# Routed expert rows loaded turned by transposing transfers, the middle stage woven, the combination summed on TensorE

### What is the reference?

```python
x = x + attention(layernorm(x), ctx, ctx, boxes, ...)        # 16 heads, 128 batches of 64 tokens
xf = layernorm(x).reshape(-1, 128)
scores = sigmoid(xf @ gate_w + bias)                          # 8 experts
top_scores, top_idx = top_k(scores, 2)
top_scores = top_scores / (sum(top_scores) + 1e-6)
up = einsum('th,ehi->tei', xf, up_w) + up_b                   # 128 -> 512, for each expert
eo = einsum('tei,eih->teh', gelu(up), down_w) + down_b        # 512 -> 128
combined = sum of the two chosen eo * 0.1, weighted by top_scores
shared = (gelu(xf @ sw_up + sb_up) @ sw_down + sb_down) * 0.1
out = shared + combined
out = out / (max(abs(out), -1) + 1e-6)
return x + out
```

### What was edited?

The statistics of the second layernorm are computed for groups 0 to 7 by DVE in the last attention tile and behind it, and for groups 8 to 15 between the turnings of groups 4 to 7. In the middle block ACT writes normed rows to a buffer of their own; ACT and DVE split them into bf16 halves that lie side by side in the 512 bytes of the row that is scattered. The norming and turning of groups 8 to 15 and the two last routings are spread between the steps of the shared expert. Every second high part of the shared hidden layer is a DVE copy instead of a second Gelu on ACT. In the routed block SyncE issues a transposing transfer of 256 rows of 256 two-byte numbers from the table, straight to the parts that PE reads, and a small transfer for the row numbers; the turning on PE and the split on ACT and DVE are gone. A load of a buffer now waits for that buffer's stores. In the combination PE adds the shared result and the two scaled results in PSUM by three matmuls of fp32 with the identity, and DVE reads the sum from PSUM.

```diff
+EARLY = 8
...
+            def x2_statistics(c):
+                dve.wait_ge(x2_s, (c + 1) * Q)
+                for q in range(Q):
+                    ins = dve.bn_stats(w["x2_bn"][:, c * Q + q, :], x2[:, c * Q + q, :])
+                ins.then_inc(x2_stats, 1)
...
+                if last:
+                    x2_statistics(0)
+                    x2_statistics(1)
+                    x2_mean(0)
...
+            for c in range(2, EARLY):
+                x2_statistics(c)
+                x2_mean(c - 1)
+            x2_mean(EARLY - 1)
...
-        xr, xT = sb("e_rows", [P, WAYS, U, ROW]), sb("e_T", [P, 2, 2, U * P], BF16)
+        xT = sb("e_T", [P, WAYS, 2, U * P], BF16)
         hid, hidp = sb("e_hidden", [P, 2, FB, U * P]), sb("e_hidden_parts", [P, 4, 2, FB, U * P], BF16)
         y, idn = sb("e_y", [P, WAYS, U, P]), sb("e_numbers", [P, WAYS, U], I32)
-        ps = c.enter_context(nc.psum_tensor("e_psum", [P, 2, BANK], F32))
...
-                sp.dma_start(xr[:, q, :, :], unit_rows(slots, bass.ds(r, U * P))).then_inc(ld[q], 16)
+                rows = bass.ds(r, U * P)
+                sp.dma_start(idn[:, q, :].unsqueeze(2), slots[rows, P:P + 1].bitcast(I32).rearrange("(k p) n -> p k n", p=P),
+                             allow_slow_non_contiguous=True).then_inc(id_ld[q], 16)
+                sp.dma_start_transpose(xT[:, q, :, :], slots[rows, 0:P].bitcast(BF16)).then_inc(ld[q], 16)
...
+                    sp.wait_ge(up_s, t + 1)
+                    sp.wait_ge(y_st[q], 16 * U * (i + 1))
                     load(t + WAYS, q)
...
-            def x_parts(t, q, i):
-                u = q % 2
-                dve.wait_ge(ld[q], 16 * (i + 1))
-                if not (isinstance(t, int) and t < WAYS):
-                    dve.wait_ge(y_st[q], 16 * U * i)
-                dve.tensor_copy(idn[:, q, :], xr[:, q, :, P].bitcast(I32)).then_inc(id_s, 1)
-                dve.wait_ge(xh_s, t + 1)
-                dve.tensor_tensor(xT[:, u, 1, :], ps[:, u, 0:U * P], xT[:, u, 0, :], ALU.subtract).then_inc(xl_s, 1)
...
-                act.activation(xT[:, u, 0, :], ps[:, u, 0:U * P], ACT.Copy).then_inc(xh_s, 1)
...
-                for k in range(U):
-                    mm = pe.transpose(ps[:, u, k * P:(k + 1) * P], xr[:, q, k, 0:P], w["ident"][:, :])
...
+                pe.wait_ge(ld[q], 16 * (i + 1))
                 if not (isinstance(t, int) and t < 2):
                     pe.wait_ge(gl_s, t - 1)
                 for j in range(FB):
-                    pe.matmul(ph[:, u, j, :], part(0, e, j * P, P), xT[:, u, 0, :], start=True, stop=False)
-                    pe.matmul(ph[:, u, j, :], part(0, e, j * P, P), xT[:, u, 1, :], start=False, stop=False)
-                    mm = pe.matmul(ph[:, u, j, :], part(1, e, j * P, P), xT[:, u, 0, :], start=False, stop=True)
+                    pe.matmul(ph[:, u, j, :], part(0, e, j * P, P), xT[:, q, 0, :], start=True, stop=False)
+                    pe.matmul(ph[:, u, j, :], part(0, e, j * P, P), xT[:, q, 1, :], start=False, stop=False)
+                    mm = pe.matmul(ph[:, u, j, :], part(1, e, j * P, P), xT[:, q, 0, :], start=False, stop=True)
...
+    R, RX = 8, 12
+    WITH = {0: (8, 9), 1: (10, 11), 3: (12,), 4: (13, 14), 5: (15,)}
+    CHOICE = {2: 4, 6: 5}
...
+        row, normed = sb("m_rows", [P, R, Q, 2, ROW]), sb("m_rows_normed", [P, NR, Q, P])
+        xT, xnT = sb("m_xT", [P, 2, Q * P]), sb("m_xT_parts", [P, RX, 2, Q * P], BF16)
...
+        def row_part(c, n):
+            return row[:, c % R, :, 0, n * P // 2:(n + 1) * P // 2].bitcast(BF16)
...
+            def rows_low(c):
+                dve.wait_ge(rh_s, c + 1)
+                dve.tensor_tensor(row_part(c, 1), normed[:, c % NR, :, :], row_part(c, 0), ALU.subtract).then_inc(rl_s, 1)
...
+            def hidden_parts(c, j):
+                i = c * FB + j
+                dve.wait_ge(gl_s, i + 1)
+                if j % 2:
+                    if c:
+                        dve.wait_ge(dn_s, (c - 1) * FB + j + 1)
+                    dve.tensor_copy(hidp[:, j, 0, :], hid[:, j % 2, :]).then_inc(hd_s, 1)
+                    dve.wait_ge(hd_s, i // 2 + 1)
+                else:
+                    dve.wait_ge(gh_s, i // 2 + 1)
+                dve.tensor_tensor(hidp[:, j, 1, :], hid[:, j % 2, :], hidp[:, j, 0, :], ALU.subtract).then_inc(lo_s, 1)
...
+                others = WITH.get(c, ())
+                k = CHOICE.get(c)
+                if k:
+                    logits_biased(k)
+                for g in others:
+                    number_rows(g)
                 if c < E:
                     expert_low(c)
-                hidden_low(c)
+                if k:
+                    choose(k, 0)
+                hidden_parts(c, 0)
+                if k:
+                    choose(k, 1)
+                    mark(k)
+                hidden_parts(c, 1)
+                for g in others[0:1]:
+                    rows_low(g)
+                    turned_low(g)
+                hidden_parts(c, 2)
+                for g in others[1:2]:
+                    rows_low(g)
+                    turned_low(g)
+                if k:
+                    place(k)
+                hidden_parts(c, 3)
...
+            for k in range(3):
+                norm_and_route(k)
+            for c in range(4, EARLY):
+                number_rows(c)
+                rows_low(c)
+                turned_low(c)
+                for n_ in range(2):
+                    g = EARLY + 2 * (c - 4) + n_
+                    statistics(g)
+                    if g > EARLY:
+                        means(g - 1)
+            means(C - 1)
+            inverse_variance()
+            choice(3)
+            shift_of()
             expert_low(E)
-            for c in range(0, 4):
+            for c in range(C):
                 shared(c)
-            norm_and_route(4)
-            for c in range(4, 8):
-                shared(c)
-            norm_and_route(5)
-            table()
-            for c in range(8, C):
-                shared(c)
+                if c == 7:
+                    table()
...
+                if c >= NR:
+                    act.wait_ge(xT_s, c - NR + 1)
+                    act.wait_ge(rl_s, c - NR + 1)
+                for q in range(Q):
+                    t = c * Q + q
+                    ins = act.activation(normed[:, c % NR, q, :], x2[:, t, :], ACT.Identity, bias=shift[:, t:t + 1], scale=rs[:, t:t + 1])
+                ins.then_inc(rn_s, 1)
...
+                act.activation(row_part(c, 0), normed[:, c % NR, :, :], ACT.Copy).then_inc(rh_s, 1)
+
+            def rows_again(c):
+                act.wait_ge(rl_s, c + 1)
                 act.activation(row[:, c % R, :, 1, 0:P], row[:, c % R, :, 0, 0:P], ACT.Copy).then_inc(rc_s, 1)
...
+                gelu(c, 0)
+                for g in others[0:1]:
+                    normed_rows(g)
+                gelu(c, 1)
+                for g in others[0:1]:
+                    turned_out(g)
+                for g in others[1:2]:
+                    normed_rows(g)
+                gelu(c, 2)
+                for g in others[1:2]:
+                    turned_out(g)
+                gelu(c, 3)
...
+                    if j == 1:
+                        for g in others[0:1]:
+                            turn(g)
+                    if j == 2:
+                        for g in others[0:1]:
+                            logits(g)
+                        for g in others[1:2]:
+                            turn(g)
+                    if j == 3:
+                        for g in others[1:2]:
+                            logits(g)
+                if c in CHOICE:
+                    ranks(CHOICE[c])
...
+        @block.tensor
+        def _(pe):
+            def body(c, v, i, first, last):
+                own = acc[:, v, :, :].rearrange("p q n -> p (q n)")
+                if not (isinstance(c, int) and c < W):
+                    pe.wait_ge(fin, c - W + 1)
+                pe.matmul(own, w["ident"][:, :], w["shared"][:, at(c, Q), :].rearrange("p q n -> p (q n)"), start=True, stop=False)
+                pe.wait_ge(first_s, c + 1)
+                pe.matmul(own, w["ident"][:, :], part[:, v, 0, :, :].rearrange("p q n -> p (q n)"), start=False, stop=False)
+                pe.wait_ge(second_s, c + 1)
+                pe.matmul(own, w["ident"][:, :], part[:, v, 1, :, :].rearrange("p q n -> p (q n)"), start=False, stop=True).then_inc(both_s, 1)
+
+            run_tiles(pe, C, W, body)
...
-                dve.wait_ge(first_s, c + 1)
-                dve.tensor_tensor(acc[:, u, :, :], part[:, v, 0, :, :], w["shared"][:, at(c, Q), :], ALU.add).then_inc(sum_s, 1)
-                dve.wait_ge(second_s, c + 1)
-                dve.wait_ge(sum_s, c + 1)
-                dve.tensor_tensor(acc[:, u, :, :], acc[:, u, :, :], part[:, v, 1, :, :], ALU.add).then_inc(both_s, 1)
                 dve.wait_ge(both_s, c + 1)
```

(105 more changed lines are left out.)

105 lines of the change are left out of this document (43 added, 62 removed).

### What does the profiler show before the change?

One profiled execution on the slowest core, in us unless ns is written; L12 is line 12 of the kernel. 1 busy time (PEld: TensorE's weight loads), 2 busy tenths in 40 slices (PEclk: granted clock), 3 DMA queues, 4 the chain that ended last, 5 costly groups with the idle time before them and its releaser, 6 DMA issues. The chain is left out here.

```text
span 1272.5 us, 50221 instructions
## 1 busy us (share of the span) xinstructions
PE 1045.3 (82%) x18070; PEld 858.7 (67%) x18087; DVE 1015.9 (80%) x1952; ACT 861.9 (68%) x1608; POOL 696.5 (55%) x964
## 2 busy tenths in 40 slices
PE   2389999999999999999999945377697999999400
PEld 2368788878887878787878834255476888888300
DVE  6678898988888888898988745657566888888498
ACT  5467777777777777777777656397595556556273
POOL 3445555555656565655555426756671777777500
PEclk9589999999999999999999975588698999999855
DMA  3411111111111111111111052111222323332174
GB/s 106 159 47 33 35 32 33 32 34 30 34 30 34 30 34 30 34 30 34 30 34 28 16 158 67 47 34 35 74 64 66 87 83 88 85 86 68 55 216 135
DMA packets 96086, 75.91 MB, mean 60 GB/s; under 512 B 15875, under 2 KB 89604, under 8 KB 95636
## 3 DMA queue, kind: packets, MB, share of 16 engines
q1 hardware_dynamic: 87316, 58.18, 16.7%
q0 software_dynamic: 8704, 16.87, 4.3%
HBM read 47.77 MB, written 28.26 MB: 60 GB/s over the span
## 5 line engine op out<-in xcount | busy, mean ns | idle before, releaser
L300 POOL TENSOR_TENSOR logits<-logits,inverse_sums 128x512 f32<-128x512 f32 x128 | 136.2, 1085 | 183.1 <-DVE inverse_sums L516 183.1
L566 ACT ACTIVATE mapped_values<-ring_psum 128x512 f32<-128x512 f32 x256 | 152.8, 597 | 105.7 <-PE ring_psum L672 96.1
L856 POOL DMA_INDIRECT results_dram<-e_y,e_numbers x144 | 169.6, 1178 | 73.5 <-DVE e_y L827 50.0
L672 PE MATMUL ring_psum<-value_map_parts,ctxT_parts 128*64 128x512 bf16 x1536 | 178.4, 382 | 0.0
L1067 POOL DMA_INDIRECT slots_dram<-m_rows,rows_to_fill x128 | 132.3, 1034 | 77.8 <-issue 36.0
L400 DVE TENSOR_TENSOR keys_and_queries<-ring_psum,bias_cols 128x512 f32<-128x512 f32 x256 | 166.6, 684 | 7.6 <-PE ring_psum L658 7.6
L882 ACT ACTIVATE e_hidden<-e_up_psum,up_biases 128x256 f32<-128x256 f32 x288 | 112.8, 474 | 79.2 <-PE e_up_psum L920 69.7
L672 PEld LDWEIGHTS ring_psum<-value_map_parts,ctxT_parts 128*64 128x64 bf16 x1536 | 89.5, 111 | 65.1 <-issue 2.2
L493 DVE TENSOR_REDUCE row_maximum<-scores_and_gates_psum 128x8 f32<-128x512 f32 x128 | 82.5, 686 | 55.2 <-PE scores_and_gates_psum L686 55.2
L726 PE MATMUL out_psum<-mapped_values,probs_turned_sb 128*64 128x128 f32 x2048 | 125.9, 276 | 0.7 <-ACT probs_turned_sb L561 0.7
L726 PEld LDWEIGHTS out_psum<-mapped_values,probs_turned_sb 128*64 128x64 f32 x2048 | 110.5, 137 | 11.8 <-issue 10.8
(11 more groups left out here) (217 smaller groups left out, 3026.3 us busy)
## 6 DMA issues: line engine op xcount, KB each, us to landing
e_rows<-slots_dram SPq DMA_DIRECT2D x72, 129.0 KB, 2.1
c_results<-results_dram SPq DMA_DIRECT2D x16, 512.0 KB, 3.9
gate_sides_tile<-gate_sides_dram SPq DMA_DIRECT2D x256, 18.8 KB, 1.6
x_tile<-in_x SPq DMA_DIRECT2D x64, 64.0 KB, 1.8
ctxT_tile<-in_ctxT SPq DMA_DIRECT2D x64, 64.0 KB, 2.0
key_centres<-key_table_dram SPq DMA_DIRECT2D x64, 64.0 KB, 3.9
x_again<-in_x SPq DMA_DIRECT2D x64, 64.0 KB, 1.8
out<-c_out SPq DMA_DIRECT2D x16, 256.0 KB, 2.4
```

The source lines that it names most:

```text
L300: pool.tensor_tensor(z[:, u, heads, :], z[:, u, heads, :], inv[:, u, heads].unsqueeze(2).to_broadcast([P, HP, S]), ALU.mult).then_inc(p_s, 1)
L566: act.activation(vp[:, n // 2, n % 2 * K4:(n % 2 + 1) * K4, :], ring[n % 3][:, :, :], ACT.Copy).then_inc(ve_s, 1)
L672: mm = pe.matmul(out, cT[:, u, cpart, toks], bmap[:, bpart, e * HP * P + n % 2 * BANK:e * HP * P + (n % 2 + 1) * BANK], start=(k == 0), st ...
L856: pool.indirect_dma_start(results, bass.IndirectOffsetOnAxis(idn[:, q, k:k + 1], 0), y[:, q, k, :], None, bounds_check=2 * T * P - 1, oob_ ...
```

### What were the times without the change?

| | |
|---|---|
| median of 3 runs | 1273.61 us (1272.89 to 1274.44) |
| profiled execution, its own time | 1274.53 us |
| its span in the trace | 1272.5 us |
| mean granted TensorE clock | 0.906 of full speed |
| PE / DVE / ACT / POOL busy | 1045.3 / 1015.9 / 861.9 / 696.5 us |
| middle block, about | 735 to 962 us of the span |
| routed block, about | 962 to 1200 us |
| combination block, about | 1200 us to the end |
| granted clock, 980 to 1180 us | 1.00 |
| granted clock, 1200 to 1272 us | 0.50, PE idle |

### What was expected?

It took GpSimd's scatters to bound the middle block, PE then GpSimd's stores the routed block, DVE the combination: 1273.6 - 24 - 8 - 8 + 4 = 1237.6 us. Predicted 1238 us, between 1216 and 1272 in 8 of 10 cases.

### Did it help?

The kernel now needs 3.7% less time.

The kernel after takes 1226.83 us (median of 4 runs, 1225.69 to 1228.2), the kernel before 1273.6 us: a ratio of 0.9633 (95% interval 0.9616 to 0.965), 46.8 us less. The span of the profiled execution is 1224.0 us instead of 1272.5.

What follows compares the result with a forecast made beforehand.

Steps and rivals of the forecast that it cites:

- 24 us from the middle block: Middle block: GpSimd's 128 scatters pace it; weaving brings late destinations and row numbers forward, gaining 24 of 41.1 us.
- 8 from the routed block: Routed block: PE's turning (29.2 us) and DVE's low part (29.7 us) vanish, GpSimd becomes the next bound; 8 us gained.
- 8 from the combination: Combination: DVE is the chain at 3.87 us a group; both adds go to PE, 8 us gained.
- 4 for statistics moved into the attention block: End of attention: the statistics moved there cost 4 us.
- the 41.1 us of waits: Middle block: GpSimd's waits among its scatters, 26.7 us for destinations and 14.4 us for row numbers that DVE writes late.
- The 193 us counted as its bound: Routed block: GpSimd's 144 stores, 169.6 us busy plus 23.5 us of issue, in a block lasting about 215 us.
- at most 21 us: Combination: upper limit of the gain from moving both adds of 16 groups from DVE to PE; 8 us was taken.
- The way to a slower kernel: Routed block: a 256-row transposing transfer holds the queue 4 us, 72 units take 288 instead of 215 us; time about 1319 us.
- eight buffers hide the transfer's latency: Routed block: the transposing transfer, without a row to price it, must only keep up with one unit per 2.9 us.

### Why was the prediction right on the time and wrong on what limits the blocks?

The prediction gave 1238 us with a range of 1216 to 1272; 1226.83 us was measured. The direction and the range held. Its sum was 24 us from the middle block, 8 from the routed block, 8 from the combination, less 4 for statistics moved into the attention block. By the traces the middle gave 17.0 us, the routed block 17.1, the combination 16.1, and the end of attention lost 1.7. That the sum came near is in part luck: the 24 us were booked for a step that is worth nothing, and without them it would have been 1261.6 us; the gain of moving the statistics, which the prediction did not have, and twice the expected gain in the two other blocks took their place.

In short, three things made the time: the statistics moved ahead of the middle block, the turning chain taken out of the routed block, and two additions taken off VectorE in the combination.

**The main cause in the middle block was the statistics, which the prediction booked as a cost.** It said that GpSimd's scatters pace the block and that the weaving of the late routings into the shared expert would bring them forward. This step failed. Of the 41.1 us of waits that it took its share from, 13.8 lie ahead of the first scatter and were no matter of the late groups. With the weaving undone (the late groups normed and routed after whole blocks of the shared expert again) the kernel took 1225.45 us, as fast as the woven one, though the last scatter came 8.1 us later (939.1 against 931.0 us): the last shared result, at 946.3 us, still came behind it. The trace of before already showed the same order, last scatter at 953.7 us and last shared result at 961.4 us; a wait of GpSimd inside a stretch is worth nothing if its last scatter does not end the stretch. What did shorten the block was its start. With the statistics of the layernorm put back in their old place, and all else as in the kernel after, it took 1248.14 us, 21.3 us more; that run also returned four loads of ACT's tables, which come with this order. Before, DVE made the statistics of eight groups from 803.78 us on, between the fourth routing and the low part of the shared weights (814.00 us), and PE waited 14.0 us for those weights. Now half of the statistics stand in DVE's idle time at the end of attention, where they cost 1.7 us and not 4, and half between the turnings. The shared expert's first matmul starts 800.1 - 744.2 = 55.9 us behind the last attention result instead of 815.8 - 742.5 = 73.3 us: 17.4 us, the block's whole gain. Of these, 7.2 us are won by the end of the fourth routing (798.2 - 744.2 against 803.7 - 742.5) and 10.2 us behind it.

**Routed block: the right mechanism, half the size.** The prediction said that PE, busy nearly throughout, loses the turning, and that GpSimd then becomes the limit at once, so it took 8 us. The first half holds: with the whole chain of turning put back on unused data the stretch from first to last unit result was 214.9 us, against 215.3 before and 199.4 after. With the turns alone put back on PE it was 208.3 us, 8.9 more; with the two DVE operations alone 200.9, which is inside the spread of kernels with an unchanged block (199.4 to 201.2 us). The rest returned only with the whole chain, its ACT part and its waits. The second half failed: with no scatter of GpSimd in the block the stretch was 201.8 us, no shorter. GpSimd was busy 156.9 us with 42.3 us of issue, 199.2 us in all, and looked full, yet removing its work gained nothing. The 193 us counted as its bound would in any case have allowed 22 us and not 8. PE, busy 19 of every 20 us, is one limit now; the queue of the transposing loads has come up beside it, at 2.81 us a unit like the block itself, without a wait of its own between 965 and 1160 us.

**Combination: the right mechanism, half the size.** The two adds, 0.61 and 0.70 us of DVE per group, went to PE; alone in the kernel before, the new combination gave 15.9 us (1257.45 against 1273.32 us). The additions did not get faster, three on PE take 2.57 us and two on DVE took 1.31, but they left the engine that was the chain: a group takes 2.57 us instead of 3.87. From the first to the last reduction that is 39.2 us instead of 57.2, 18.0 less. A slow start takes back 1.9: the first reduction comes 8.9 us after the first load instead of 7.0, as the first matmuls follow each other at up to 1.9 us instead of 0.86. The prediction took 8 of at most 21 us because of PSUM reads, transfers and the clock; only the clock cost something, and less than allowed: the reduction took 690 ns from PSUM and 686 from SBUF, the transfers went from two thirds to 0.85 of the DMA engines without setting the pace, and the granted clock, 0.50 from 1170 to 1180 us, was 0.99 from 1180 to 1216 us with PE busy throughout.

**The way to a slower kernel did not occur, but it was near.** It needed a transposing transfer to hold its queue for 4 us instead of under 2.9. Two of the first loads, which wait for nothing, show the queue's pace outside the loop (kernel after; start, us):

```profile
953.82 0.39 SPq L833 DMA_DIRECT2D e_numbers<-slots_dram  x1
954.35 1.22 SPq L835 DMA_TRANSPOSE e_T<-slots_dram  x1
956.33 0.39 SPq L833 DMA_DIRECT2D e_numbers<-slots_dram  x1
956.85 1.22 SPq L835 DMA_TRANSPOSE e_T<-slots_dram  x1
```

A pair takes 2.51 us here and 2.81 us in the loop, and the units run at 2.81 us, so there is nothing to spare. The prediction also said that eight buffers hide the transfer's latency. They hid the plain loads, issued 20.9 to 22.0 us ahead of PE; the transposing loads, which also wait for the stores of the unit eight before, are issued 3.2 to 4.3 us ahead, and the first of them took 2.8 us to be usable. This step held only just.

Open: the middle block with the statistics put back took 226.3 us, 7.4 more than before, of which 3.9 stand ahead of the shared expert's first matmul; so the split rows, the weaving and the DVE copies together may cost that much, but kernels with the same middle block differ by 3.3 us in this stretch (201.9 to 205.2 us), and the split rows were not run alone. Neither Gelus, weaving nor scatters pace the 146 us of the shared expert, and what does is not shown. In the routed block no run speeds up or relieves the load queue alone. Nor was it tried which half of the moved statistics is worth more.

### What carries over to other kernels?

Before counting the waits of an engine as a gain, look whether its last instruction ends the stage; here the last scatter started 7.7 us before the last shared result, and bringing them forward was worth nothing. Small serial work in front of a stage (statistics, weights) is paid in full by everything behind it: moved into idle time of the stage before and into gaps between other steps, it was the whole gain of this stage. An engine whose busy and issue time add up to the whole stretch may only be following; take its work away before calling it the limit. The number of buffers says little on how far ahead a load runs; read the time from its issue to its first use, before and after.

### What did the runs show of the hardware?

- A transposing transfer of 256x256 two-byte numbers kept SyncE's queue 1.22 us at its issue, where the plain load of the same rows kept it 0.33 us (and the small transfer of the row numbers 0.39). A pair of the two followed the next after 2.51 us outside the loop and 2.81 us in it. Between 1000 and 1150 us the share of busy time of the DMA engines rose from 0.30 to 0.42 for 92 instead of 85 GB/s; the queue's packets rose from 87,316 to 135,700, which is 672 more for each of the 72 units. The Trainium skill, Advanced Engine Details and Errata, section X-Bar Transpose (TRN2), says that on trn2 transpose DMAs are as fast as regular ones. This case's trace does not agree for the issue, 1.22 us against 0.33; the DMA share was higher too, though the small transfers have a part in that.
- An fp32 matmul of 512 columns took 0.86 us at a granted clock of 0.99, where bf16 matmuls of 512 columns, in the shared expert of the same kernel, followed each other at 0.22 us at a clock of 1.00 (941.12, 941.33 and 941.55 us). The Trainium skill, FP8 and Floating Point Precision, section TensorE Precision Notes, counts four passes for true fp32; the ratio of 3.9 agrees.
- The granted clock was 0.50 (1.2 GHz) in the combination of before, where PE is idle. With the additions on PE, in the kernel before with only the new combination, it averaged 0.67 from 1203 to 1216 us and was 1.00 (2.4 GHz) from 1216 to 1250 us. In the kernel after, three fp32 additions on PE took 2.57 us a group once the clock was up, where two on DVE had taken 1.31; the gain was that DVE lost them, not that PE adds faster.
- ACT loaded its tables 8 times between 735 and 965 us instead of 12, at 1.28 us each; the kernel with the weaving undone has 8 too, the one with the statistics put back 12, so part of what moving the statistics brought may be the four table loads.
